# DeepFM on one core: written-out programs, resident gathered rows, two narrow last groups, one gather moved to the sync engine

### What does this kernel compute?

```python
emb = emb_tables[f_idx, x_sparse]                 # [512, 26, 32]
lin = lin_tables[f_idx, x_sparse]                 # [512, 26]
linear_logit = lin.sum(axis=1)
s = emb.sum(axis=1)
fm_logit = 0.5 * ((s * s).sum(axis=-1) - (emb * emb).sum(axis=(1, 2)))
h = jnp.concatenate([emb.reshape(512, 26 * 32), x_dense], axis=1)   # [512, 845]
h = jax.nn.relu(h @ W0 + b0)                      # 1024 wide
h = jax.nn.relu(h @ W1 + b1)                      # 512 wide
h = jax.nn.relu(h @ W2 + b2)                      # 256 wide
dnn_logit = (h @ Wout + bout)[:, 0]
return jax.nn.sigmoid(linear_logit + fm_logit + dnn_logit)
```

### Which lines change?

All loops are written out, and the groups become five: three of 128 samples and two of 64. Every gathered row has a place of its own for the whole run (quad_rows and pair_rows hold all blocks), the row numbers of all gathers are computed once at the start, and GpSimd waits only for these. The sync engine issues all weight loads without waits between them. The gather of the last quad of the last block is no longer GpSimd's: the sync engine loads its 128 row numbers into registers and issues 128 DMAs of one row each. The dense features go straight into x_t, and the first layer's bias becomes a 78th row of the tail slice, so that ScalarE takes two slices of h1 in one instruction. The squares are summed by ScalarE's accumulating activation from the gathered rows, where VectorE reduced a squared x_t before. The product that sums the embeddings stands before the third layer.

```diff
-GROUP = 4
+QUADS = 6
+SLICES = QUADS + 1
+TAIL_SLICE = QUADS
+ORDER = [TAIL_SLICE] + list(range(QUADS))
+SP_QUAD, SP_BLOCK = QUADS - 1, 15
+LOADED = 16
+GROUPS = [range(0, 4), range(4, 8), range(8, 12), range(12, 14), range(14, 16)]
...
-        quad_rows = sb("quad_rows", [P, QUADS, GROUP, ROW])
-        pair_rows = sb("pair_rows", [P, GROUP // 2, ROW])
-        x_t = sb("x_t", [P, SLICES, WIDTH])
+        quad_rows = sb("quad_rows", [P, QUADS, BLOCKS, ROW])
+        pair_rows = sb("pair_rows", [P, PAIRS, ROW])
+        x_t = sb("x_t", [P, SLICES, BATCH])
...
-            for i, k in enumerate(ORDER[1:]):
-                if i:
-                    before = ORDER[i - 1]
-                    sp.wait_ge(gathered[before], arrived(before, 1))
+            for k in range(QUADS):
                 sp.dma_start(w0_sb[:, k, :], w0[k * P:k * P + P, :]).then_inc(w0_loaded[k], 16)
...
+            half = M1 // 2
+            for n in range(2):
+                sp.dma_start(w1_sb[:, n * half:(n + 1) * half, :], w1_rows[:, n * half:(n + 1) * half, :]
+                             ).then_inc(w1_loaded[n], 16)
             sp.dma_start(w2_sb[:], w2.rearrange("(m p) n -> p m n", p=P)).then_inc(w2_loaded, 16)
 
-            sp.wait_ge(probs_ready, GROUPS)
+            sp.wait_ge(sp_ids_ready, 1)
+            for first in range(0, P, LOADED):
+                _, ids = nc.values_load_multi_w_load_instructions(
+                    sp_id[0:1, first:first + LOADED], engines=[mybir.EngineType.SP], min_val=0, max_val=rows - 1,
...
+                for p, row in enumerate(ids, first):
+                    sp.dma_start(quad_rows[p:p + 1, SP_QUAD, SP_BLOCK, :], table[bass.ds(row, 1), :]
+                                 ).then_inc(sp_rows_landed, 16)
+
+            sp.wait_ge(probs_ready, len(GROUPS))
...
+            for g, blocks in enumerate(GROUPS):
+                if g < 2:
+                    pool.wait_ge(ids_ready, g + 1)
+                for pair in range(blocks[0] // 2, blocks[-1] // 2 + 1):
+                    gather(gathered[g][TAIL_SLICE], pair_rows[:, pair, :], pair_column(g, pair))
+                for q in range(QUADS):
+                    for b in blocks:
+                        if (q, b) == (SP_QUAD, SP_BLOCK):
+                            continue
+                        gather(gathered[g][q], quad_rows[:, q, b, :], quad_column(g, q, b))
...
-            with pe.Fori(0, GROUPS) as g:
+            for g in range(len(GROUPS)):
                 multiply_group(g)
...
+            def square_group(g):
+                blocks = GROUPS[g]
+                for pair in range(blocks[0] // 2, blocks[-1] // 2 + 1):
+                    nc.scalar.activation(pair_squares[:, pair, :], pair_rows[:, pair, 0:D], ACT.Square,
+                                         accum_out=pair_sq[:, pair:pair + 1])
+                for b in blocks:
+                    done = nc.scalar.activation(quad_squares[:, b], quad_rows[:, :, b, 0:D], ACT.Square,
+                                                accum_out=quad_sq[:, b:b + 1])
+                done.then_inc(squares_ready, 1)
...
+                for m in range(M1 // 2):
+                    act.wait_ge(l0_done, g * (M1 // 2) + m + 1)
+                    nc.scalar.activation(h1[:, 2 * m:2 * m + 2, cols(g)], ps1[:, m, :, 0:width], ACT.Relu
+                                         ).then_inc(h1_ready, 1)
```

More of the change, by code:

```diff
@@ L22, with pair_column, quad_column, deepfm @@
 BANK = 512
-GROUP = 4
-def deepfm(nc, table, slots, w0, w1, w2, dense_t, columns, out):
+QUADS = 6
[5 more added lines that the diff above has]
+GROUPS = [range(0, 4), range(4, 8), range(8, 12), range(12, 14), range(14, 16)]
+def pair_column(group, pair):
+    before = sum(len(g) // 2 * (2 * QUADS + 1) for g in GROUPS[:group])
+    return before + pair - GROUPS[group][0] // 2
+def quad_column(group, quad, block):
+    blocks = GROUPS[group]
+    return pair_column(group, blocks[0] // 2) + len(blocks) // 2 + quad * len(blocks) + block - blocks[0]
+def deepfm(nc, table, slots, w0, w1, w2, dense_t, columns, sp_slots, out):
     rows, ROW = table.shape
@@ L29, in deepfm @@
     BATCH = out.shape[0]
-    DENSE = dense_t.shape[0]
+    EXTRA = dense_t.shape[0]
     IN, H1 = w0.shape
     H2, H3 = w2.shape
-    FEATURES = (IN - DENSE) // D
+    PAIR = P // 2
+    TAIL = PAIR + EXTRA
+    FEATURES = (IN - EXTRA) // D
     VOCAB = rows // FEATURES
[L35 to L39, removed]
     BLOCKS = BATCH // BLOCK
-    UNIT = 2 * QUADS + 1
-    GATHERS = BLOCKS // 2 * UNIT
-    GROUP_IDS = GROUP // 2 * UNIT
+    PAIRS = BLOCKS // 2
+    GATHERS = slots.shape[2]
+    FIRST = pair_column(1, GROUPS[1][0] // 2)
     M1, M2, M3 = H1 // P, H2 // P, H3 // P
[L45 to L51, removed]
+    assert D == BLOCK and QUADS * P + TAIL == IN and H3 == 2 * P
+    B1, B2 = 0, M2
     WOUT = B2 + M3
@@ L86, in deepfm @@
         warm = sb("warm", [1, 1])
[L87 to L98, removed]
+        h1 = sb("h1", [P, M1, BATCH])
+        h2 = sb("h2", [P, M2, BATCH])
+        h3 = sb("h3", [P, M3, BATCH])
+        quad_squares = sb("quad_squares", [P, BLOCKS, QUADS, D])
+        pair_squares = sb("pair_squares", [P, PAIRS, D])
+        quad_sq = sb("quad_sq", [P, BLOCKS])
+        pair_sq = sb("pair_sq", [P, PAIRS])
+        quad_lin = sb("quad_lin", [P, BLOCKS])
+        part = sb("part", [P, BLOCKS])
+        pair_part = sb("pair_part", [P, PAIRS])
+        wide = sb("wide", [P, BATCH])
+        emb_sum = sb("emb_sum", [P, BATCH])
+        s_sq = sb("s_sq", [P, BATCH])
         probs = sb("probs", [1, BATCH])
@@ L103, in deepfm @@
         ps2 = ps("ps2", [P, M2 // 2, 2, BANK // 2])
-        ps3 = ps("ps3", [P, BANK])
+        ps3 = ps("ps3", [P, M3, BANK // 2])
         ps_row = ps("ps_row", [P, BANK])
[L106 to L111, removed]
         slot_loaded = [sem(f"slot_loaded{n}") for n in range(2)]
@@ L116, in deepfm @@
         w0_loaded = [sem(f"w0_loaded{k}") for k in range(SLICES)]
-        w1_loaded = [sem(f"w1_loaded{k}") for k in range(W1_PIECES)]
+        w1_loaded = [sem(f"w1_loaded{k}") for k in range(2)]
         w2_loaded = sem("w2_loaded")
@@ L121, in deepfm @@
         id_step = sem("id_step")
[L122 to L127, removed]
+        ids_ready = sem("ids_ready")
+        gathered = [[sem(f"gathered{g}_{k}") for k in range(SLICES)] for g in range(len(GROUPS))]
         x_ready = sem("x_ready")
@@ L147, in deepfm, with cols @@
         stored = sem("stored")
+        sp_slot_loaded = sem("sp_slot_loaded")
+        sp_id_step = sem("sp_id_step")
+        sp_ids_ready = sem("sp_ids_ready")
+        sp_rows_landed = sem("sp_rows_landed")
+        def cols(group):
+            blocks = GROUPS[group]
+            return slice(blocks[0] * BLOCK, (blocks[-1] + 1) * BLOCK)
         block = ctx.enter_context(nc.Block())
@@ L152, in _ @@
         def _(sp):
-            for n, some in enumerate((slice(0, GROUP_IDS), slice(GROUP_IDS, GATHERS))):
+            for n, some in enumerate((slice(0, FIRST), slice(FIRST, GATHERS))):
                 sp.dma_start(slot[:, :, some], slots[:, :, some]).then_inc(slot_loaded[n], 16)
-            sp.dma_start(dense[PAIR:TAIL, :], dense_t).then_inc(dense_loaded, 16)
-            sp.dma_start(w0_sb[0:TAIL, QUADS, :], w0[QUADS * P:IN, :]).then_inc(w0_loaded[QUADS], 16)
+            sp.dma_start(sp_slot[:], sp_slots).then_inc(sp_slot_loaded, 16)
@@ L165, in _ @@
             w1_rows = w1.rearrange("(m p) n -> p m n", p=P)
[L166 to L175, removed]
@@ new lines, in _ @@
+            for first in range(0, P, LOADED):
+                _, ids = nc.values_load_multi_w_load_instructions(
+                    sp_id[0:1, first:first + LOADED], engines=[mybir.EngineType.SP], min_val=0, max_val=rows - 1,
+                    skip_runtime_bounds_check_because="VectorE has clamped these row numbers into the table")
+                for p, row in enumerate(ids, first):
+                    sp.dma_start(quad_rows[p:p + 1, SP_QUAD, SP_BLOCK, :], table[bass.ds(row, 1), :]
+                                 ).then_inc(sp_rows_landed, 16)
@@ L183, in _, with gather @@
         def _(pool):
-            def gather(slice_, dst, index):
+            def gather(done, dst, at):
                 pool.indirect_dma_start(
                     out=dst, out_offset=None, in_=table,
[L187 to L210, removed]
+                    in_offset=bass.IndirectOffsetOnAxis(ap=row_id[:, at:at + 1], axis=0),
+                ).then_inc(done, 16)
+            for g, blocks in enumerate(GROUPS):
[8 more added lines that the diff above has]
+                        gather(gathered[g][q], quad_rows[:, q, b, :], quad_column(g, q, b))
         @block.vector
@@ L232, in _ @@
[L232 to L243, removed]
@@ L272, in sum_group @@
[L272 to L284 removed]
+            nc.vector.memset(weight[:, 1:2], 0.5 * BLOCK / P).then_inc(weight_set, 1)
@@ new lines, in row_ids @@
+            def row_ids(piece, some):
```

(178 more changed lines are left out.)

125 lines of the change are left out of this document (23 added, 102 removed).

### What does the profiler show before the change?

The page is one execution under the profiler, slowest core; times in us unless marked ns, Lnnn a source line. Parts: engine busy times, 40 slices in busy tenths (PEclk is TensorE's granted clock), DMA queues, the critical chain, the costliest instruction groups (busy, mean ns, idle before and its releaser), DMA issues.

```text
span 152.2 us, 2252 instructions
## 1 busy us (share of the span) xinstructions
PE 108.6 (71%) x808; PEld 103.1 (68%) x808; DVE 33.5 (22%) x140; ACT 23.7 (16%) x74; POOL 98.6 (65%) x108
## 2 busy tenths in 40 slices
PE   0048557628681699996999993296999947629994
PEld 0047547617671698995998983186998947529993
DVE  2221101110663110112760011106621101116500
ACT  3000000000430033000714000004333000006233
POOL 0577777777777777777777777777777777720000
PEclk9999996995997589999999999959999995996999
DMA  2742355336565611111111111111101111110000
GB/s 43 234 130 61 129 151 151 74 94 155 116 182 113 197 13 13 13 13 13 13 13 13 13 13 13 13 14 14 14 12 12 17 14 14 13 9 0 0 0 1
DMA packets 6614, 8.08 MB, mean 53 GB/s; under 512 B 2425, under 2 KB 4729, under 8 KB 6612
## 3 DMA queue, kind: packets, MB, share of 16 engines
q1 hardware_dynamic: 3284, 6.29, 14.1%
q0 software_dynamic: 3328, 1.76, 9.7%
HBM read 8.05 MB, written 0.00 MB: 53 GB/s over the span
## 4 chain that ended last, share of the span: by engine, by line
POOL 61%; issue 24%; PE 9%; DMA 3%; POOLq 1%; DVE 1%; ACT 0%; ACTq 0%
POOL quad_rows L185 56%; PE ps L316 8%; POOL pair_rows L185 5%; DMA quad_rows<-table,group_id 2%; DMA slot<-slots 1%; POOLq L61 1%; POOLq L209 0%; PE ps_row L367 0%; ACT probs L399 0%; POOLq L196 0%; DVE x_t L266 0%; PE ps_row L363 0%; PE ps_row L370 0%; PE ps L359 0%; DVE group_id L230 0%
## 5 line engine op out<-in xcount | busy, mean ns | idle before, releaser
L185 POOL DMA_INDIRECT quad_rows<-table,group_id x96 | 90.8, 945 | 29.3 <-issue 29.3
L316 PE MATMUL ps<-x_t,w_sb 128*128 128x128 f32 (+1 forms) x448 | 65.8, 314 | 36.5 <-DVE x_t L266 26.8
L316 PEld LDWEIGHTS ps<-x_t,w_sb 128*128 128x128 f32 (+1 forms) x448 | 62.1, 225 | 40.2 <-DVE x_t L266 29.5
L316 PE MATMUL ps<-h,w_sb 128*128 128x128 f32 x320 | 38.8, 284 | 5.0 <-DMA w_sb<-w 5.0
L316 PEld LDWEIGHTS ps<-h,w_sb 128*128 128x128 f32 x320 | 38.2, 200 | 5.4 <-issue 5.4
L384 ACT ACTIVATE h<-ps,col 128x128 f32<-128x128 f32 x56 | 16.6, 372 | 123.3 <-PE ps L316 123.3
L266 DVE STREAM_TRANSPOSE x_t<-quad_rows 128x128 f32<-128x128 f32 x24 | 7.4, 310 | 94.7 <-DMA quad_rows<-table,group_id 94.7
L185 POOL DMA_INDIRECT pair_rows<-table,group_id x8 | 7.7, 960 | 6.4 <-issue 6.4
L297 DVE TENSOR_REDUCE sq_sum<-x_sq 128x128 f32<-128x768 f32 x4 | 6.0, 1491 | 4.6 <-ACT x_sq L392 4.6
L276 DVE TENSOR_REDUCE emb_sum<-x_t 128x128 f32<-128x768 f32 x4 | 6.0, 1492 | 2.4 <-PE ps L316 2.4
L247 DVE COPY group_id<-row_id 128x4 int32 (+1 forms) x28 | 4.7, 168 | 0.0
(11 more groups left out here) (26 smaller groups left out, 14.5 us busy)
## 6 DMA issues: line engine op xcount, KB each, us to landing
w_sb<-w SPq DMA_DIRECT2D x11, 512.0 KB, 3.6
quad_rows<-table,group_id POOLq DMA_INDIRECT x96, 2.5
w_sb<-w SPq DMA_DIRECT2D x1, 308.0 KB
pair_rows<-table,group_id POOLq DMA_INDIRECT x8
slot<-slots SPq DMA_DIRECT2D x1, 78.0 KB, 2.7
col<-columns SPq DMA_DIRECT2D x1, 72.5 KB, 4.0
slot<-slots SPq DMA_DIRECT2D x1, 26.0 KB, 2.2
dense<-dense_t SPq DMA_DIRECT2D x1, 26.0 KB
```

The costliest lines, as they stand in the source:

```text
L185: pool.indirect_dma_start(out=dst, out_offset=None, in_=table, in_offset=bass.IndirectOffsetOnAxis(ap=index, axis=0),).then_inc(gathered[s ...
L316: return nc.tensor.matmul(ps_, w[0:rhs.shape[0], k, m * P:m * P + P], rhs, start=start, stop=stop, skip_group_check=True)
```

### How fast was the old version?

| | before |
|---|---|
| median of 3 runs | 154.22 us (152.48 to 154.74) |
| profiled execution | span 152.2 us; nearest of the three times 152.48 us |
| TensorE passes, busy | 108.6 us (71%), 808 |
| TensorE weight loads, busy | 103.1 us (68%), 808 |
| VectorE, busy | 33.5 us (22%) |
| ScalarE, busy | 23.7 us (16%) |
| GpSimd, busy | 98.6 us (65%), 108 instructions, 104 of them gathers |
| chain that ended last | GpSimd 61%, issue 24%, TensorE 9%, DMA 3% |
| mean granted clock of TensorE | 0.922 of full speed |

### What did the forecast say?

Gathers set the pace up to the third group, then TensorE's load-bound narrow passes: 116.2 + 384 x 0.108 = 157.7, plus 2.4 and 3.2, about 163 us. Predicted 162.5 us, range 145 to 167; slower 0.63.

### Faster or slower?

Change in run time: +8.2%.

The changed kernel is slower: 1.082 times the time before (95% interval 1.073 to 1.091), 166.3 us against 153.9 us (medians of the executions compared). Of its six executions those of 166.10, 166.26 and 166.74 us are compared, and those of 184.95 us (the one profiled), 185.20 and 202.82 us are not, since every comparison here leaves out executions more than 1.5% above the fastest of their kernel. In the profiled one the granted clock fell from 1.00 to 0.50 at about 143 us, so its rows are read up to there.

What follows compares the result with a forecast made beforehand.

Steps and rivals of the forecast that it cites:

- a narrow pass is bound by its weight load: TensorE passes of the two 64-sample groups: the 128-column weight load sets the time, so each stays near 0.108 us.
- the extra passes count in full: Kernel's end: from 116 us TensorE runs 384 passes instead of 192 on the last 128 samples, reaching 157.7 us.
- The strongest way to the other side: Last two groups: loads hide, a narrow pass takes 0.057 us, end at 145 us; faster by over 2% given 0.28.
- The activations, the closing products and the end: After the 384 passes: 2.4 us for activations between layers and closing products, 3.2 from last wide pass to end.
- the sync engine's 128 transfers have slack: Single-row loads replacing the last gather: 100 us of slack; last row 1.25 us earlier, but TensorE is behind by then.
- written-out programs and resident rows change little: Up to the third group: gathers, one every 1.24 us, set the pace, so these parts change little.

### Why was the prediction right, and where its sum was off?

The main cause: halving the samples of a group does not shorten a TensorE pass, because loading the 128 columns of weights takes as long as streaming 128 samples. The last 128 samples therefore cost 384 passes of 0.114 us instead of 192, some 22 us of additional TensorE time, and it lies where the gathers cannot hide it. The kernel took 166.3 us with the two narrow groups and 150.5 us with one last group of 128 in their place.

- That a narrow pass is bound by its weight load: right, and shown. With 64 samples it took 12.72/112 = 0.114 us; streaming the 64 columns twice left it at 0.114 us and the kernel at 166.3 us; loading half of the weight columns (half of the outputs left out in the last three groups) brought it to 0.060 us and the kernel to 145.8 us. It was read ahead of the change from one difference: 200 ns for a load of 128 columns against 82 ns for one column. The Trainium skill's page "TensorE: Matmul & The Clock Gate", section "LDWEIGHTS (loading the stationary operand)", gives the time of a load as its columns divided by 1.2, in ns; by it a load takes an estimated 107 ns for 128 columns and 53 ns for 64. The runs agree that the weight columns set it, at 7 to 13% more and at a granted clock of 1.00: 0.114 us a pass with 128 weight columns, 0.060 with 64.
- That the extra passes count in full because TensorE starts on the last 128 samples at 116 us: right. It started at 118 us, had the first half done at 140.8 us, and the last rows, gathered by 132.4 us, waited. With one last group of 128 and all else kept the kernel took 150.5 us. That is 16 us less and not 22, because TensorE then waits for the last rows and runs its last slice from 134.3 us on.
- The strongest way to the other side, loads that hide and 145 us, describes the kernel with half of the load left out (145.8 us): its sum was sound, its condition was not met.
- The size: 162.5 us was forecast, 166.3 us measured, inside the range of 145 to 167. The pass was put at 0.108 us, a value that no row gave (the loads differ by 118 ns, a wide pass took 114), and took 0.114 (384 x 0.006 = 2.3 us more). TensorE started at 117.0 us and not 116.2 where the narrow columns are streamed twice, a kernel of the same time. The activations, the closing products and the end took some 3.6 us there (164.4 - 117.0 - 384 x 0.114) where 2.4 + 3.2 had been put down. So the span of 164.4 us is close to the sum of 163.3 partly by luck, as errors of 2.3, 0.8 and -2.0 us nearly cancel. And the sum, like the 152.2 us that it was built on, was a span; the time of an execution is 1.8 us longer (166.2 us beside a span of 164.4 us).
- That the sync engine's 128 transfers have slack: right, though 54 us of it and not 100. They were issued from 15 to 78 us, 0.49 us each, and not needed before 132 us. What they are worth was left out of the sum, since TensorE was behind by then. With a wide last group they bring 2.9 us (153.3 to 150.5): 1.26 for the gather and 1.6 because TensorE, which waits less for the last rows, runs the last slice in 2.05 us at a granted clock of 1.00 instead of 3.66 us at 0.51.
- That written-out programs and resident rows change little: right. Four wide groups, written out, with every gather on GpSimd, took 153.3 us, 0.998 of the time before (0.992 to 1.005).

### What carries over to other kernels?

Before a matmul is made narrower, compare the time of its weight load with that of its stream: here, in float32, a load of 128 columns and a stream of 128 columns both take 0.114 us, so a group of 64 samples pays the price of 128, and the end of the kernel, where nothing hides it, is the worst place for it. Work taken off the engine that sets the pace is only worth its time if the next engine does not lose it again: two gathers more moved off GpSimd brought 0.3 us (150.5 to 150.2) until TensorE was kept running in its wait, and then 1.8 us (148.7). Where TensorE only waits for data, useless products in the wait can pay: they did here even where they ran 0.6 us past the arrival of the data (153.3 to 152.3 us).

### What did the runs show that was not expected?

- With the narrow groups at the start, a pass took 0.216 us for 85 us of uninterrupted work, and the kernel 171.9 us (171.6 to 172.8 in its four executions); streaming each of these products twice, with the same loads, made a pass 0.114 us and the kernel 150.5 us. TensorE was as busy with loads and passes in both; only the columns streamed differ. So TensorE can stay at its lower level (1.2 of 2.4 GHz) through 85 us of passes bound by their loads, without a pause. That it is the clock rests on three readings: the pass time is nearly that of a stretch with a granted clock of 0.50 (0.208 us); the first 24 passes of the wide group behind had it too (0.208 us) before that group went on at 0.114 us; and in the profiled execution of the changed kernel the granted clock did fall from 1.00 to 0.50 at about 143 us, after 25 us of narrow passes with hardly a pause. With the narrow groups at the start the clock's column itself read 1.00 throughout. The Trainium skill's page "TensorE: Matmul & The Clock Gate", section "Seeing it yourself", warns that the recorded events of the clock can be unreliable; this run agrees.
- After a wait of 2.7 to 3.0 us TensorE mostly ran the next 16 passes in 3.4 to 3.7 us, at a granted clock of 0.51 to 0.55, and after waits of 1.0 to 1.9 us mostly in 2.05 us at 1.00. There are exceptions both ways: 2.65 us after 2.95 us of waiting, 3.79 us after 1.82.
